# Experts taken in half-batch slots, with part of their second layer as one plain float32 product

**Trace summary.** The page is one execution under the profiler, slowest core; times in us unless marked ns, Lnnn a source line. Parts: engine busy times, 40 slices in busy tenths (PEclk is TensorE's granted clock), DMA queues, the critical chain, the costliest instruction groups (busy, mean ns, idle before and its releaser), DMA issues.

```text
span 157.5 us, 2191 instructions
## 1 busy us (share of the span) xinstructions
PE 143.0 (91%) x684; PEld 110.8 (70%) x684; DVE 124.6 (79%) x333; ACT 86.6 (55%) x113; POOL 10.4 (7%) x18
## 2 busy tenths in 40 slices
PE   7999999899989499999999999999999999999800
PEld 7444699688968268888888888888888888656500
DVE  3049487977699997699699698896996998955994
ACT  3085389614232576755956767587577577740100
POOL 0000000422560000000000000000000000000220
PEclk9999999957999999999999999999999999999955
DMA  4799800000000641630040030030020210000012
GB/s 134 278 406 441 370 6 0 0 0 0 4 0 3 228 174 49 228 120 18 0 133 0 0 133 0 0 133 0 30 103 0 96 37 0 0 0 4 2 67 67
DMA packets 3816, 12.85 MB, mean 82 GB/s; under 512 B 824, under 2 KB 1232, under 8 KB 3424
## 3 DMA queue, kind: packets, MB, share of 16 engines
q1 hardware_dynamic: 3088, 12.20, 20.6%
q10 hardware_dynamic: 720, 0.55, 1.2%
HBM read 12.18 MB, written 0.57 MB: 81 GB/s over the span
## 4 chain that ended last, share of the span: by engine, by line
PE 70%; DVE 19%; issue 4%; DMA 3%; POOL 2%; ACT 1%; DVEq 0%; POOLq 0%
PE pair L1083 8%; PE pair L1085 8%; PE pair L1084 8%; PE pair L1072 8%; PE pair L1075 7%; PE pair L1073 7%; PE pair L964 5%; PE pair L985 3%; DMA wl<-w_l 3%; DVE branch L935 3%; DVE n_st L678 2%; PE pair L972 2%; POOL n_inv L402 2%; PE pair L983 1%; DVE x L818 1%
## 5 line engine op out<-in xcount | busy, mean ns | idle before, releaser
L502 ACT ACTIVATE w2m<-pair,bias 128x1024 f32<-128x1024 f32 x28 | 31.3, 1116 | 25.3 <-PE pair L1075 24.5
L731 DVE TENSOR_TENSOR hidl<-w2m,hidh 128x1024 fp32r<-128x1024 f32 x28 | 34.3, 1224 | 7.8 <-ACT hidh L506 7.3
L1072 PE MATMUL pair<-hsh,w1h 128*128 128x512 f32 x56 | 22.6, 404 | 1.6 <-ACT hidh L506 1.6
L1083 PE MATMUL pair<-hidh,w2h 128*128 128x512 f32 x56 | 22.3, 398 | 0.8 <-DVE hidl L731 0.8
L1075 PE MATMUL pair<-hsl,w1h 128*128 128x512 f32 x56 | 22.2, 397 | 0.0
L1084 PE MATMUL pair<-hidh,w2l 128*128 128x512 f32 x56 | 22.0, 392 | 0.0
L1085 PE MATMUL pair<-hidl,w2h 128*128 128x512 f32 x56 | 22.0, 392 | 0.0
L1073 PE MATMUL pair<-hsh,w1l 128*128 128x512 f32 x56 | 21.9, 390 | 0.0
L402 POOL TENSOR_TENSOR n_inv<-n_v,expo 128x8 f32<-128x8 f32 (+1 forms) x5 | 6.9, 1387 | 139.9 <-DVE n_v L667 139.9
L506 ACT ACTIVATE hidh<-pair,bias 128x1024 fp32r<-128x1024 f32 x14 | 15.5, 1106 | 0.0
L1072 PEld LDWEIGHTS pair<-hsh,w1h 128*128 128x128 f32 x56 | 10.5, 188 | 4.3 <-ACT hidh L506 2.0
(11 more groups left out here) (170 smaller groups left out, 222.4 us busy)
## 6 DMA issues: line engine op xcount, KB each, us to landing
w1raw<-w SPq DMA_DIRECT2D x1, 2048.0 KB, 11.8
w2raw<-w SPq DMA_DIRECT2D x1, 2048.0 KB, 16.1
rot<-rot_all SPq DMA_DIRECT2D x1, 1536.0 KB, 6.7
hs<-gates_all SPq DMA_DIRECT2D x3, 512.0 KB, 3.6
gates<-gates_all SPq DMA_DIRECT2D x3, 512.0 KB, 3.6
wsm<-w_small SPq DMA_DIRECT2D x1, 730.0 KB, 7.2
xf<-x_feat SPq DMA_DIRECT2D x2, 256.0 KB, 4.3
hs<-gates_all SPq DMA_DIRECT2D x2, 256.0 KB, 3.3
```

The source lines that it names most:

```text
L502: ins = A_(hid[c % NHID], src, ACT.Relu, bias=b)
L731: V.tensor_tensor(hidl[c % NBUF][:], hid[c % NHID], hidh[c % NBUF][:].bitcast(F32), ALU.subtract).then_inc(hid_lo, 1)
L1072: M(o, w1h[par][:, cs], flat(hsh, h), start=True, stop=False)
L1083: M(o, w2h[par][:, cs], hidh[i][:, half[h]], start=(c == 0), stop=False)
```

**Timings so far.**

| | before |
|---|---|
| time, median of 3 | 160.6 us (159.81 to 160.62) |
| the profiled execution's own time | 159.61 us |
| its span (first to last instruction) | 157.5 us |
| TensorE (PE) busy | 143.0 us, 91% |
| weight loads (PEld) busy | 110.8 us, 70% |
| VectorE (DVE) busy | 124.6 us, 79% |
| ScalarE (ACT) busy | 86.6 us, 55% |
| GpSimd (POOL) busy | 10.4 us, 7% |
| chain that ended last | PE 70%, DVE 19%, issue 4%, DMA 3% |
| mean granted TensorE clock | 0.955 |

**Task.**

```python
# stage 0: one of three small gelu MLPs per sample, then a residual and a layer norm
out = where(c == 0, gelu(x @ w1_nr + b1) @ w2_nr + b2,
      where(c == 1, gelu(x @ w1_tsr + b1) @ w2_tsr + b2,
                    gelu(gelu(x @ w1_sr + b1) @ w2_sr + b2) @ w3_sr + b3))
x = layernorm(x + out) * gamma + beta
# stage 1: layer norm, norm over the 128 tokens, style from the subject's embedding, mixture of experts
h = layernorm(x) * ln_g + ln_b
h = (h - mean_tokens(h)) * rsqrt(var_tokens(h) + 1e-8) * gamma[b] + beta[b]
combine = top-2 of softmax(h @ router_w), renormed          # tokens x 8 experts
hid  = relu(einsum('nd,edf->nef', h, exp_w1) + exp_b1)      # 8 experts, 128 -> 512
eout = einsum('nef,efd->ned', hid, exp_w2) + exp_b2         # 512 -> 128
x = x + einsum('ned,ne->nd', eout, combine)
# stage 2: adapter of the sample's domain: down to 32, gelu, expert, up to 128, residual, layer norm
# stage 3: rotation of feature pairs by the sample's theta and phi
```

**Patch.**

- An expert is taken for one half of the tokens at a time: 16 slots (half, expert) in the order of `SLOTS`, the first five all of half 0. The work of stage 0 and the norms is done for half 0 first; that of half 1 is put between the products of the first slots.
- The 64 chunks of 512 tokens form 32 units of two. In units 12 to 27 the second layer is three float32r products as before; in the 16 others it is one plain float32 product on the relu's result and the raw weights, with no high and low parts. In the split units ScalarE makes the relu and the high part, VectorE the low part.
- High and low weights have six buffers in place of two. Gated outputs have four buffers, and all but three are added into x2T by a DMA that accumulates, issued by GpSimd.
- One inverse root (of half 0's token norm) is computed on VectorE by two steps from a guess; the others stay on GpSimd. The adapters are picked ahead of their product, for eight samples and not for 18 table entries.
- The integer inputs are first on the queue of SyncE, the columns of biases first on that of ScalarE. The expert weights come in four transfers.

The core of the diff (`stats`, `variance`, `link` and `TR` are small helpers):

```diff
...
+SLOTS = ((0, 0), (0, 1), (0, 2), (0, 3), (0, 4), (1, 0), (1, 1), (0, 5),
+         (1, 2), (0, 6), (1, 3), (0, 7), (1, 4), (1, 5), (1, 6), (1, 7))
+SECOND = (1, 5, 2, 3, 6, 7, 4)
+NS = len(SLOTS)
+NCH = FC * NS
+NU = NCH // 2
+FIRST_SPLIT = 12
+LAST_SPLIT = 28
+AT = {ge: i for i, ge in enumerate(SLOTS)}
+NW = 6
+NHID = 4
+NBUF = 3
+NRING = 4
+LAG = 4
+DIRECT = (AT[0, NE - 1], AT[1, NE - 2], AT[1, NE - 1])
...
+    return FIRST_SPLIT <= u < LAST_SPLIT
...
+            sp.dma_start(intb[:], ints.partition_broadcast(P)).then_inc(ld_int, 16)
+            for g in range(NG):
+                sp.dma_start(xf[:, half[g]], x_feat[:, half[g]]).then_inc(ld_xf[g], 16)
             sp.dma_start(wsm[:], w_small).then_inc(ld_small, 16)
             sp.dma_start(cst[:], consts).then_inc(ld_small, 16)
             sp.dma_start(rowp[:], rows.partition_broadcast(P)).then_inc(ld_rows, 16)
+            sp.dma_start(w1raw[:, 0:2, :], w1[:, 0:2, :]).then_inc(ld_first[0], 16)
+            sp.dma_start(w2raw[:, 0:2, :], w2[:, 0:2, :]).then_inc(ld_first[1], 16)
+            sp.dma_start(w1raw[:, 2:NE, :], w1[:, 2:NE, :]).then_inc(ld_rest[0], 16)
+            sp.dma_start(w2raw[:, 2:NE, :], w2[:, 2:NE, :]).then_inc(ld_rest[1], 16)
...
+            def add_out(s):
+                g, e = SLOTS[s]
+                pool.wait_ge(out_gated, s + 1)
+                if e == 0:
+                    pool.wait_ge(x2T_init, g + 1)
+                else:
+                    pool.wait_ge(out_added[g], 16 * e)
+                pool.dma_start(x2T[g], gated[s % NRING], accum_op=ALU.add).then_inc(out_added[g], 16)
...
             act.dma_start(colt[:], cols).then_inc(ld_col, 16)
+            act.dma_start(wl0[:, 0:4, :], w_l0[:, 0:4, :]).then_inc(ld_wl0a, 16)
+            act.dma_start(wl0[:, 4:9, :], w_l0[:, 4:9, :]).then_inc(ld_wl0b, 16)
...
+            def relu(n):
+                u = n // 2
+                e = SLOTS[n // FC][1]
+                src, b = bank[HID_BANKS[n % 4]][:], bias_w[:, e, n % FC:n % FC + 1]
+                act.wait_ge(hid_mm, n + 1)
+                if u >= NHID:
+                    if split_unit(u - NHID):
+                        act.wait_ge(hid_lo, splits_until(u - NHID))
+                    else:
+                        act.wait_ge(hid_used, 2 * (u - NHID) + 2)
+                ins = A_(chunk(hid, n), src, ACT.Relu, bias=b)
+                if split_unit(u):
+                    if split_unit(u - NBUF):
+                        act.wait_ge(hid_used, 2 * (u - NBUF) + 2)
+                    ins = A_(chunk(hidh, n), src, ACT.Relu, bias=b)
+                ins.then_inc(hid_f, 1)
...
+            for u in range(NU):
+                relu(2 * u)
+                if u == 0:
+                    gate_exp(0)
+                relu(2 * u + 1)
+                if u == 1:
+                    first_high(3)
+                if u == 2:
+                    first_high(4)
+                if u == 3:
                     turned_gates(0)
+                if u == 4:
+                    normed(1)
+                if u == 5:
+                    first_sum(1)
+                if u == 6:
+                    styled(1, range(G, NB), hs_ready[1])
+                    second_high(1)
+                if u == 7:
+                    first_high(5)
+                if u == 8:
+                    gate_exp(1)
+                    second_high(5)
+                if u == 9:
+                    second_high(2)
+                if u == 10:
                     turned_gates(1)
+                    act.wait_ge(ang_set, 1)
+                    A_(trig[:], ang[:], ACT.Sin).then_inc(trig_done, 1)
+                if u == 13:
+                    second_high(3)
+                if u == 14:
+                    first_high(6)
+                    second_high(6)
+                if u == 16:
+                    first_high(7)
+                    second_high(7)
+                    adapter_rows(0)
+                if u == 17:
+                    second_high(4)
+                if u == 18:
+                    adapter_rows(1)
+                if u == 20:
+                    bring_in(ACT.Gelu)
+                if u == 27:
+                    adapter_gelu(0)
+            adapter_gelu(1)
...
+            def split_hidden(u):
+                dve.wait_ge(hid_f, 2 * u + 2)
+                if split_unit(u - NBUF):
+                    dve.wait_ge(hid_used, 2 * (u - NBUF) + 2)
+                V.tensor_tensor(hidl[u % NBUF][:], hid[u % NHID], hidh[u % NBUF][:].bitcast(F32),
+                                ALU.subtract).then_inc(hid_lo, 1)
...
+            def gate_out(s):
+                e = SLOTS[s][1]
+                dve.wait_ge(hid_used, FC * s + FC)
+                dve.wait_ge(ld_gates[s % NRING], 16 * (s // NRING + 1))
+                if s == NRING - 1:
+                    dve.wait_ge(x2T_mm, 2)
+                if s >= NRING:
+                    before_g, before_e = SLOTS[s - NRING]
+                    if s - NRING in DIRECT:
+                        dve.wait_ge(out_sum, 1)
+                    else:
+                        dve.wait_ge(out_added[before_g], 16 * (before_e + 1))
+                V.scalar_tensor_tensor(gated[s % NRING], bank[OUT_BANKS[s % 2]][:], bias_w[:, e, FC:FC + 1],
+                                       gates[s % NRING], ALU.add, ALU.mult).then_inc(out_gated, 1)
...
+            root = first_stats(0)
+            style_step(2, hyp1[:], SH, col(C_HB1), True)
+            first_rows(0, root)
+            root = second_stats(0, root)
+            style_step(3, hyp2[:], SH, col(C_HB2), False)
+            style_step(4, sty1[:], SH // 2, col(C_SB1, SH // 2), True)
+            dve.wait_ge(inv_ready, root)
+            for b in range(G):
+                ins = V.tensor_scalar(z[:, b, :], x1[:, b, :], n2.mv[:, b, 0:1], n2.inv[:, b:b + 1],
+                                      ALU.subtract, ALU.mult)
+            ins.then_inc(z_ready[0], 1)
+            style_rows()
+            first_low(0)
+            turned_stats(0)
...
+            inverse_sqrt3(0, meanwhile)
+            style_factors(0)
+            dve.wait_ge(style_mul, 1)
+            for b in range(2):
+                ins = V.tensor_scalar(hs[:, b, :], turned_part(b), mulT[:, b:b + 1],
+                                      addT[:, b:b + 1], ALU.mult, ALU.add)
+            ins.then_inc(hs_ready[0], 1)
+            dve.wait_ge(hs_ready[0], 1)
+            dve.wait_ge(hs_part, 1)
+            split_styled(0)
+            first_low(1)
+            best_logits(0)
+            combine(0)
+            root = first_stats(1)
+            first_rows(1, root)
+            root = second_stats(1, root)
+            dve.wait_ge(inv_ready, root)
+            V.scalar_tensor_tensor(nmr[:, gs[1]], n2.mv[:, gs[1], 0], -1.0, n2.inv[:, gs[1]],
+                                   ALU.mult, ALU.mult).then_inc(nmr_ready, 1)
+            first_low(2)
+            first_low(3)
+            gate_out(0)
+            turned_stats(1)
+            root = variance(n3, 1, TOK_EPS, lng2[:])
+            for i in range(3):
+                link(shift(i, 1))
+            dve.wait_ge(inv_ready, root)
+            style_factors(1)
+            first_low(4)
+            gate_out(1)
+            dve.wait_ge(hs_ready[1], 1)
+            split_styled(1)
+            best_logits(1)
+            gate_out(2)
+            combine(1)
+            second_low(1)
+            first_low(5)
+            second_low(5)
+            gate_out(3)
+            domains()
+            reduced_angles()
...
+            second_low(2)
+            gate_out(4)
+            for u in range(FIRST_SPLIT, LAST_SPLIT):
+                split_hidden(u)
+                if u % 2 == 1:
+                    s = (u - 3) // 2
+                    gate_out(s)
+                    if s in DIRECT:
+                        add_direct(s)
+                if u == 14:
+                    rotation_rows()
+                    second_low(3)
+                if u == 15:
+                    first_low(6)
+                    second_low(6)
+                if u == 17:
+                    first_low(7)
+                    second_low(7)
+                if u == 19:
+                    second_low(4)
+            dve.wait_ge(rot_done, 16)
+            root = last_stats(0)
+            gate_out(NS - 3)
+            last_rows(0, root)
+            gate_out(NS - 2)
+            add_direct(NS - 2)
+            gate_out(NS - 1)
+            root = last_stats(1)
+            last_rows(1, root)
...
+            def hidden(n):
+                s, c = n // FC, n % FC
+                g, e = SLOTS[s]
+                w, cs, o = e % NW, slice(c * P, (c + 1) * P), bank[HID_BANKS[n % 4]][:]
+                if n >= 4:
+                    pe.wait_ge(hid_f, n - 3)
+                if c == 0:
+                    pe.wait_ge(w1_lo, e + 1)
+                    if e == 0:
+                        pe.wait_ge(hsh_ready, g + 1)
```

(219 more changed lines are left out.)

912 lines of the change are left out of this document (329 added, 583 removed).

**Outcome.** New time over old: 0.957, so faster.

The changed kernel takes 153.69 us (median of 4, 151.73 to 154.95) against 160.61 us (159.81 to 160.78) for the kernel before on the same chip. The ratio is 0.957, 95% interval 0.952 to 0.962. The profiled execution has a span of 151.5 us, against 157.5.

A forecast was written before the change was run, and what follows sets the result against it. TensorE was taken to bound the expert stream: start near 29 us, products 96, half 1 and adapters 10, waits 7, ending near 142 us. With 12.5 us to the end, span 153 to 154, time settled at 154.5 us, range 148.5 to 161.

The forecast's parts named there:

- Plain float32 costs TensorE: Second layer in the expert stream: plain product 0.91 us against 0.70 us for three float32r products, costing 7 us.
- all would be triples: Expert stream with every second layer as three float32r products: 89 us, against 96 us with 32 plain products.
- The start: Before the expert stream: with half 0 alone, experts begin near 29 us, some 16 us earlier.
- Stage 0 of half 0: Head of the kernel: stage 0 with half 0 alone ends near 15 us, against 26.3 us for both halves.
- the norm chain: Between stage 0 and the experts: with half the samples in each step, it ends near 29 us.
- The waits in the stream: Expert stream: 4 us lost to ScalarE's load in the split units, 3 us more for half 1's norms.
- products 96: Expert stream on TensorE: 96 triples at 0.70 us and 32 plain products at 0.91 us, an estimate of 96 us.
- half 1's and the adapters' work: Within the expert stream: half 1's turns, its logits and the adapters' products, formerly outside it, take 10 us.
- The end of the kernel: From the last gated output to the end: 12.5 us before, nearly the same after.
- the 3 us between span and time: Gap between the profiled span and the measured time: 3 us, said to stay.
- ScalarE's four banks: Expert stream: four banks let ScalarE run behind, the reason given for settling slightly lower, at 154.5 us.

The follow-up runs named there:

- the statistics first: Changed kernel with VectorE taking half 0's stage 0 statistics before the copy of the style's first product, two next style steps moved back: 153.11 us, ratio 0.954.

**Why the prediction was right, and where its steps missed.**

**The main cause.** The experts' products, which bound the kernel, begin 12.45 us earlier (33.2 and not 45.7 us), because only half the samples go through stage 0 and the norms before them. With half 1's norms put back ahead of the experts the first product moved to 52.3 us and the kernel took 169.4 us instead of 153.7: 19.05 us of later start made the span 15.7 us longer, and the 3.4 us between are work and waits that left the stream. The plain float32 units were kept in that run, and its stream, with half 1's norms taken out of it, still took 103.0 us against 99.3 before the change, so they are not the gain by themselves.

Most of the earlier start comes from stage 0 and not from shorter norms: stage 0 ends 9.4 us earlier (16.9 and not 26.3 us), and from there to the first product it takes 16.3 us where it took 19.4. The inverse root that moved to VectorE doesn't explain it: from the variance to the factor made of the root 2.0 us pass, and 1.4 us on GpSimd for half 1 in the run with its norms ahead. Neither this root nor the deeper buffers, the accumulating transfers and the picked adapters were taken back alone; what each adds isn't shown.

**Plain float32 costs TensorE, as forecast; the term was too large.** The prediction took 0.91 us against 0.70 us, 7 us for 32 chunks. In the stream a plain chunk takes 1.55 us and two split ones 2.79 us, so 32 plain ones cost 5.0 us. The 0.91 us came from four products in stage 0; in the stream the same kind of product took 0.86 us. With all 64 chunks plain the time was 158.0 us and the stream 4.2 us longer.

**What the plain form buys was priced nowhere in the sum.** The prediction compared with a stream in which all would be triples, 89 us, as if that could be had. With the first 12 units split as well, and TensorE's products fewer, the kernel took 163.25 us: TensorE was busy for 38.9 of the first 48.3 us of the stream, with the granted clock at a mean of 0.89, where after the change it was busy for 45.5 of 46.8 us at 1.00. ScalarE and VectorE have half 1's norms, its logits and the weights' parts to do in just that stretch. Some of those waits are a matter of the order on VectorE, of which only one was tried. So the two parts of the change belong together as far as is shown: the skewed order gives the early start, and plain units keep it for 0.16 us a chunk. The last four units gain by it too: with them split as well the kernel took 167.45 us.

**The start was forecast too early.** The prediction had the experts begin near 29 us, 16 us earlier than before; they begin at 33.2. Stage 0 of half 0 was to end near 15 us and ended at 16.9, and the norm chain was to take 14 us and took 15.0, from VectorE's first statistics at 18.2 us to the first product at 33.2; 1.3 us lie between, most of it in VectorE's wait for a product of the style chain that stood on TensorE's queue behind one of half 1. About 1.7 of the 1.9 us that stage 0 ended late lie in its first eight product instructions, which took 5.1 us: their weight loads start 0.85 us apart up to 9.2 us and 0.43 us apart behind it, and eight at 0.43 us make 3.4. That is the pace of TensorE's lower clock: in the run with all chunks plain, loads lie 0.85 us apart where the granted clock is 0.50, from 7.7 to 11.1 us. As to the chain, halving the samples shortened its steps by less than half: GpSimd's inverse root took 1.64 us for eight samples before and still takes 1.0 us for four. Moving the weights ahead of the biases on the queue again did not change it: the first product came 1.7 us sooner, the stream only 0.3 us, and the time was 153.7 us.

**The waits in the stream were forecast too long.** The prediction took 7 us, 4 of them for ScalarE, which it saw as full in the split units before any conversion of weights. Between 77 and 128 us ScalarE was busy for 43.3 of 51 us and TensorE for 50.2. With all chunks plain ScalarE's busy time fell by 20.7 us, and the stream was 4.2 us longer where the plain chunks alone make 5.0: at most some 0.8 us can have been lost to the split form's work on ScalarE and VectorE. The likely reason, read from the rows and not tested, is that TensorE's own side work (adapter products, token rows, down and up products), about 5 us, falls in the same stretch and gives ScalarE the time for its conversions. The waits seen on TensorE in the whole stream are 1.3 us for a low part of the weights and 0.8 us for the adapter rows. The sum set against what was measured: start 29 and 33.2, products 96 and 94.2 (32 chunks at 1.55 and 16 pairs at 2.79), half 1's and the adapters' work 10 and about 9, waits and the rest 7 and about 3; end of the stream 142 and 139.7.

**The end of the kernel was forecast well.** 12.5 us from the last gated output before, 11.85 us after. Before, VectorE had the first half's last rows ahead of the second half's statistics, which began 4.8 us after that output; now they wait for TensorE and begin 4.1 us after it.

**The nearness of the number is in part luck.** One right mechanism carries the forecast of 154.5 us, but three of its terms miss by 4, 2 and 4 us and largely cancel: a later start against a cheaper plain form and fewer waits. Its own terms, 142 us, 12.5 us and the 3 us between span and time, add up to 157.5 us; it wrote 153 to 154 us for the span, and took some 2 us more off for ScalarE's four banks without a row that gives them. The 3 us were too many as well: they set a median of 160.6 us against the span of an execution that took 159.6 us, 2.1 us above its span of 157.5; after the change it was 153.4 us for a span of 151.5, 1.9 us.

**What to carry to other kernels.**

Where a long run of matrix products waits for a chain of small steps over the whole batch, take half the batch through the chain, start the products on it, and put the other half's chain between them; read from the trace which products can be run before that half is needed. Then look at who works under those first products: if the engines that feed TensorE are also those of the chain, a costlier product that needs less from them can be worth its price there. Here it was in the first 12 units and the last four, in the orders tried, and not in the 16 between, where plain products made the kernel 158.0 us and not 153.7. Price such a product by the distance of two starts in a steady stretch, and check the other direction too, with the cheap form everywhere.

**What the runs showed of the hardware.**

The first four products of stage 0 are the same instructions in all runs after the change, and begin at 6.3 to 6.5 us behind about 2 us of idle time of TensorE (with the weights ahead of the biases on ScalarE's queue at 4.75 us, behind 0.3 us). Their pace differs from execution to execution. After the change (timeline, the four gelus that follow them):

```profile
8.63 0.69 ACT L478 ACTIVATE branch<-bank,colt 128x512 f32<-128x512 f32 x1 [4.99 <-PE bank L1051]
9.91 0.69 ACT L478 ACTIVATE branch<-bank,colt 128x512 f32<-128x512 f32 x1 [0.60 <-PE bank L1051]
```

With all units split:

```profile
7.61 1.48 ACT L478 ACTIVATE branch<-bank,colt 128x512 f32<-128x512 f32 x2 [3.97 <-PE bank L1066]
```

The first gelu starts 2.2 us after the first product in one execution and 1.2 us in the other; the weight loads of these products lie 0.85 us apart up to 9.2 us in the first, and 0.43 us apart in the second. The first is half the pace of the second, the ratio of 1.2 to 2.4 GHz, though the profile gives a granted clock of 1.00 for both stretches. In the first that figure rests on no record: the trace's clock records begin at 9.4 us, just where the pace doubles, and in the second at 4.4 us, before the products. With the statistics first they begin at 12.5 us, and all eight loads before lie 0.85 us apart. In the run with all chunks plain the loads lie 0.43 us apart up to 7.4 us and then 0.85 us, and there the granted clock is recorded as 0.50, from 7.7 to 11.1 us. The fourth gelu starts 5.2 us after the first product after the change, 3.7 us with all units split and 6.7 us with the statistics first: up to 3 us at the head of the kernel, in the chain that sets the start of the experts. It may be a part of the spread of 151.7 to 155.0 us of the changed kernel; only profiled executions show it. The start of the stream holds this difference too (33.2 us after the change, 31.7 with all units split); the length behind it doesn't. The Trainium skill, on the page "TensorE: Matmul & The Clock Gate", Part 1, says that a gate passes only some of the array's clock pulses, by how busy the array has been; the two paces of these products agree with that. The idle time just before them doesn't decide it here: behind 0.3 us of it, with the weights ahead of the biases, loads lie 0.85 us apart up to 6.6 us, and behind 1.9 us, with all units split, 0.43 us. What does, no run here shows.
